# A graph network with a skip LSTM on one core: a new order of jobs on every engine, and fp32 operands in the edge part of the last iteration

## Chip, cores and metric

The kernel runs on one core of a Trainium2 chip. The metric is the device time of one execution in microseconds (us); lower is better. The engines are TensorE (PE in the profile, its weight loads PEld), VectorE (DVE), ScalarE (ACT), GpSimd (POOL) and SyncE (SP), which here only issues transfers.

## What is computed

`x` is 16 x 512 x 128, `adj` 512 x 512, all float32. Cut to what matters:

```python
h = relu(einsum('ts,bsh->bth', adj, x @ Wg0 + bg0))
h = relu(einsum('ts,bsh->bth', adj, h @ Wg1 + bg1))
for p in 1..4:                      # windows of p tokens, the last one replaced
    h[:, p-1::p] = lstm_last(Wih[p-1], Whh[p-1], bias, windows of p of h)
x = layernorm(x + h)
Xq, Xv = x @ W_lin.T, x @ W_val.T   # 4 heads of 32
e = sum(leaky_relu(Xq[src] + Xq[dst], 0.2) * a) + log(adj[src, dst] + 1e-8)
attn = softmax of e over the edges of one src      # 256 edges
y = segment_sum(attn * Xv[dst], src) @ W_out.T
out = layernorm(x + y)
```

## The kernel before

**Tiling.** Four iterations (i = 0 to 3), each on a group of four batches. Tokens are reordered on the host so that each LSTM step reads whole runs of columns. Products that must keep float32 accuracy are made of three fp32r products (`exact3`, L1009 to L1011: high x high, high x low, low x high); ACT writes the high half of an operand, DVE or POOL the low one. Some products are plain fp32, and leave two records each in the trace.

**Jobs.** Each engine walks a list that is written out by hand: `PE_ORDER`, `ACT_ORDER`, `DVE_ORDER`, `POOL_ORDER`, `SP_ORDER`. A word is one job, `i:` sets the iteration of those behind it, and on PE `@` gives the PSUM banks. Each engine runs its list strictly in order; a job waits on semaphore counts that are computed from the positions in the lists, so a job that has to wait holds up all behind it on its engine. PE also waits in `claim` until a bank's former holder has been read.

- `X` loads a batch and splits it (SP transfer, ACT L613 high, POOL L523 low, two buffers: a load waits for the split two batches back). `U`, `Z`, `Y`, `H` are the two graph layers: PE products, ACT and DVE copies and splits. `CA` splits `adj`, `W` sets up bias terms, `LW` splits the LSTM weights (ACT L601, DVE L890, POOL L527). `KEYS`, `P`, `E`, `EA`, `LN` sort the edges once and make the log term.
- `Lptk` is step t of the LSTM with window p, half k: PE makes its gates; on ACT `i`, `g`, `f`, `o` are the gates (L576), `TC` the tanh (L654), `R` the high half of the new state; on DVE `C` is the cell, `S` the state, `D` its low half (L840, L843).
- `N` (L1167) transposes chunk c of the result into PSUM, DVE adds it to the residual input (L925), `ST` takes statistics (L851 to L857), POOL raises to the power -1/2 in `RS` (L534) and scales the shift, ACT `A` normalises (L584).
- In iterations 0 to 2 `PUT` stores the rows to DRAM, `G` on POOL gathers the 512 edge end rows in four indirect transfers (L566), `GS` on DVE adds source and destination rows (L953), `GX` transposes. In the last iteration `SG` makes one-hot picks, and `GM0` to `GM2` and `GX` (L1022) multiply them with the normalised rows, whose halves `XH` and `XL` make.
- `Q` and `V` are the two projections of the edges, `SC` (L1201) the scores, `SCA` and `SCB` on DVE (L970 to L987) the segmented softmax, `AB` (L1208) spreads the weights, `MW` (L1216) is the product with `W_out`, `O` (L1227) sums the edges into nodes. `VT`, `RT`, `F`, `OUT` normalise and store. In the last iteration `O` begins with two products that put the residual into its bank (L1223), and DVE's `VT` reads that bank.

Of the kernel before, what the change touches and what calls it, by code (L numbers as in the profile page):

```python
# [69 lines left out]
def back(b, i, n):  # L70
# [6 lines left out]
    U0@0 U1@1 W@23 Z0@4 Z1@5 U2@6 Y0@7 Y1@0 U3@1 Z2@2 Z3@3 1: U0@4 0: P@5 Y3@6 H1@1 Y2@3 H0@0 H3@2 H2@7 E@51  # L77
    L102@643 L100@027 L101@643 L103@027 1: U1@1 Z0@5 0: L200@643 L201@027 1: Z1@5 Y0@4 0: LN@1 1: U2@6 0: L210@3205
    L211@1742 1: Y1@6 Z2@0 U3@3 Y2@5 0: L301@714 L300@206 1: Z3@3 2: U0@1 0: L311@5470 L310@2631 1: Y3@5 0:
    L321@4702 L320@6315 N0@4 L401@702 2: Z0@3 0: L400@165 2: U2@0 0: N1@7 N2@4 L411@2651 L410@7406 2: U1@2 0:  # L80
    L421@5147 2: Z1@0 0: L420@3612 2: U3@5 0: L431@4073 L430@6125 1: H1@0 H0@4 H2@7 H3@3 2: Y0@1 0: N3@6 2: Z2@2 1:
    L100@504 L101@736 L103@520 L102@471 L200@362 2: Y1@7 3: U0@4 2: Z3@3 Y2@5 3: U1@0 1: L201@176 L210@3425 0: GX0@1
    GX3@0 GX1@6 1: L211@7342 L301@510 3: Z0@6 0: GX2@7 2: Y3@3 0: Q0@4 3: Z1@2 0: V0@1 Q1@5 1: L300@067 L311@1243 0:
    SC@0 1: L310@7562 3: U3@1 1: L321@4350 3: U2@7 0: AB0@6 AB1@2 V1@4 1: L320@3501 L400@674 0: MW1@2 1: L401@530 0:
    MW0@1 1: L410@6472 0: O1@0 O2@3 1: L411@5146 0: O0@7 O3@2 1: L420@0351 L421@4672 L430@3051 N2@6 L431@4725 2:
    H2@0 H3@3 1: N0@1 2: H1@6 1: N1@7 2: H0@4 3: Y1@2 Y0@5 2: L100@013 3: Z2@7 2: L101@641 L103@036 1: N3@2 3: Z3@4
    2: L102@130 L200@261 L201@306 L210@1203 3: Y3@5 2: L211@4672 L301@103 3: Y2@5 1: GX0@6 GX2@4 GX1@7 GX3@2 2:
    L300@103 L311@6415 1: Q0@0 Q1@3 2: L310@2674 1: SC@1 V1@5 2: L321@0362 L320@7451 1: V0@2 AB0@0 AB1@7 2: L400@345
    1: MW0@6 MW1@1 2: L401@207 L410@3456 1: O2@0 O1@7 2: L411@1234 L420@5607 1: O3@2 2: L421@1346 1: O0@0 2:
    L430@5273 N1@1 L431@4602 N2@5 3: H0@7 H2@3 2: N3@1 3: H3@6 2: N0@4 3: H1@0 L100@527 L102@134 L101@605 L103@271  # L90
# [1199 lines left out]
```

## Time and profile before

| | us |
|---|---|
| median of 3 runs (lowest, highest) | 508.89 (508.08, 508.98) |
| the profiled execution, its own time | 505.43 |
| its span, first to last instruction | 503.6 |
| PE busy in the span | 453.4 (90%) |
| DVE, ACT, POOL busy | 383.8, 355.6, 93.2 |

Each iteration has a stretch of LSTM steps in which jobs of the graph layers of the next iteration and of the edge part of the former one stand between the steps. The first 57 us are set-up and graph layers of iteration 0, the last 37 us are the edge part of iteration 3 alone. A matmul record is longer than the distance to the next one, since they are pipelined.

### The profile page before, as it was taken

How to read it: one execution, taken by the hardware profiler on the slowest of the kernel's cores; microseconds unless marked ns; L12 is line 12 of the kernel's file. 1: busy time of each engine (PE TensorE's matmuls, PEld its weight loads, DVE VectorE, ACT ScalarE, POOL GpSimd, SP SyncE). 2: the span in 40 equal slices, each digit the busy share in tenths (PEclk: the TensorE clock that was granted, in tenths of full speed). 3: DMA queues.
4: the chain of work that ended last, by engine and by line, in shares of the span. 5: the costliest groups of instructions: out<-in, count | busy, mean ns of one | idle time of the engine just before them, and what ended most of it. 6: DMA issues, size and time to landing. Idle time of an engine off the chain costs nothing.

```text
span 503.6 us, 7621 instructions
## 1 busy us (share of the span) xinstructions
PE 453.4 (90%) x2524; PEld 391.6 (78%) x2524; DVE 383.8 (76%) x974; ACT 355.6 (71%) x733; POOL 93.2 (19%) x110
## 2 busy tenths in 40 slices
...
DMA packets 29386, 23.64 MB, mean 47 GB/s; under 512 B 2546, under 2 KB 25460, under 8 KB 29092
## 3 DMA queue, kind: packets, MB, share of 16 engines
...
HBM read 15.82 MB, written 7.34 MB: 46 GB/s over the span
## 4 chain that ended last, share of the span: by engine, by line
PE 55%; DVE 23%; ACT 11%; issue 5%; DMA 3%; POOL 2%; SPq 0%; POOLq 0%; DVEq 0%; ACTq 0%
PE ps L1009 10%; PE ps L1011 10%; PE ps L1010 10%; PE ps L1065 6%; PE ps L1061 5%; PE ps L1062 5%; ACT gates L576 5%; DVE stats L851 3%; PE ps L1156 2%; PE ps L1201 1%; DVE mv L854 1%; DVE rec L843 1%; DMA x_in<-x 1%; DVE cell L804 1%; DMA res<-adjT 1%
## 5 line engine op out<-in xcount | busy, mean ns | idle before, releaser
L576 ACT ACTIVATE gates<-ps,lbias 128x256 f32<-128x256 f32 (+3 forms) x312 | 160.4, 573 | 28.3 <-PE ps L1065 26.3
L534 POOL TENSOR_TENSOR rstd<-rstd,half_c 128x4 f32<-128x4 f32 x32 | 35.1, 1098 | 293.5 <-DVE rstd L857 293.5
L1009 PE MATMUL ps<-h_t,wl_s 128*128 128x256 f32 (+3 forms) x240 | 81.4, 339 | 1.6 <-DVE h_t L912 1.4
L1010 PE MATMUL ps<-h_t,wl_s 128*128 128x256 f32 (+3 forms) x240 | 79.6, 332 | 0.0
L1011 PE MATMUL ps<-h_t,wl_s 128*128 128x256 f32 (+3 forms) x240 | 79.6, 331 | 0.0
L1061 PE MATMUL ps<-rec,wl_s 128*128 128x256 f32 (+3 forms) x192 | 59.0, 314 | 2.3 <-ACT rec L666 1.4
L654 ACT ACTIVATE gates<-cell 128x512 f32<-128x512 f32 (+2 forms) x88 | 45.2, 523 | 21.1 <-DVE cell L805 15.7
L1065 PE MATMUL ps<-rec,wl_s 128*128 128x256 f32 (+3 forms) x192 | 53.6, 320 | 6.8 <-DVE rec L843 6.7
L1062 PE MATMUL ps<-rec,wl_s 128*128 128x256 f32 (+3 forms) x192 | 58.7, 312 | 0.0
L1009 PEld LDWEIGHTS ps<-h_t,wl_s 128*128 128x128 f32 x240 | 45.7, 191 | 7.4 <-DVE h_t L912 1.9
L584 ACT ACTIVATE res<-res,shift,rstd 128x128 f32<-128x128 f32 x108 | 44.5, 489 | 8.5 <-POOL shift L539 8.5
L1010 PEld LDWEIGHTS ps<-h_t,wl_s 128*128 128x128 f32 x240 | 45.8, 191 | 4.1
L1011 PEld LDWEIGHTS ps<-h_t,wl_s 128*128 128x128 f32 x240 | 45.7, 190 | 3.7
L1065 PEld LDWEIGHTS ps<-rec,wl_s 128*128 128x128 f32 x192 | 34.1, 191 | 10.4 <-DVE rec L843 8.7
L1061 PEld LDWEIGHTS ps<-rec,wl_s 128*128 128x128 f32 x192 | 36.5, 190 | 4.9 <-ACT rec L666 2.1
L1062 PEld LDWEIGHTS ps<-rec,wl_s 128*128 128x128 f32 x192 | 36.5, 190 | 1.5
L800 DVE TENSOR_TENSOR cell<-gates 128x512 f32<-128x512 f32 (+3 forms) x40 | 24.8, 621 | 10.0 <-ACT gates L576 9.7
L523 POOL TENSOR_TENSOR xs<-x_in,xs 128x512 fp32r<-128x512 f32 x16 | 21.0, 1318 | 59.8 <-ACT xs L613 59.8
L802 DVE TENSOR_TENSOR gates<-gates 128x256 f32<-128x256 f32 (+3 forms) x48 | 23.9, 497 | 10.7 <-ACT gates L576 10.4
L1009 PE MATMUL ps<-adj_s,xs 128*128 128x512 f32 x64 | 27.1, 423 | 5.0 <-POOL xs L523 5.0
L819 DVE TENSOR_TENSOR hf<-gates 128x512 f32<-128x512 f32 (+3 forms) x48 | 24.9, 537 | 8.7 <-ACT gates L654 8.3
L825 DVE TENSOR_TENSOR gates<-gates 128x256 f32<-128x256 f32 (+3 forms) x48 | 23.7, 493 | 6.6 <-ACT gates L654 3.4
...
## 6 DMA issues: line engine op xcount, KB each, us to landing
x_in<-x SPq DMA_DIRECT2D x16, 256.0 KB, 3.4
res<-x SPq DMA_DIRECT2D x16, 256.0 KB, 3.1
out<-res SPq DMA_DIRECT2D x16, 256.0 KB, 2.6
rows_d<-res SPq DMA_DIRECT2D x12, 256.0 KB, 2.6
res<-adjT SPq DMA_DIRECT2D x4, 256.0 KB, 5.7
...
```

The source lines that it names most:

```text
L534: pool.tensor_tensor(r, r, half_c[:, 0:1].broadcast_to([128, G]), ALU.pow).then_inc(S[done], 1)
L576: act.activation(gates[:, s, g, 0:w], gate_bank(p, t, k, i, g)[:, 0:w], ACT.Tanh if g == GG else ACT.Sigmoid, bias=lbias[:, 0, p - 1, g:g ...
L584: ins = act.activation(res[:, b, k, :], (out_sum(k, i) if n else res[:, :, k, :])[:, b, :], ACT.Identity, scale=rstd[:, k, b:b + 1], bias= ...
L654: act.activation(gates[:, s, GG, 0:w], cell[:, s, 0:w], ACT.Tanh).then_inc(S["tanh_done"], 1)
L800: TT(c, g[:, GI, :], g[:, GG, :], ALU.mult).then_inc(S["cell_ready"], 1)
L819: ins = TT(piece(to, u, p), piece(o, u, p), piece(c, u, p), ALU.mult)
L1009: mm(o, l[HI], r[HI], start=start, stop=False)
L1010: mm(o, l[HI], r[LO], start=False, stop=False)
L1011: return mm(o, l[LO], r[HI], start=False, stop=stop)
L1061: mm(o[n], weights(m, p, todo[n])[HI], new[HI], start=(t == 0), stop=False)
L1062: mm(o[n], weights(m, p, todo[n])[LO], new[HI], start=False, stop=False)
L1065: mm(o[n], weights(m, p, todo[n])[HI], new[LO], start=False, stop=True).then_inc(S["gate_full"], 1)
```

## The change

All five order lists are new. In the last iteration four things are different. The edge columns are stored in fp32 in the tile of `hf` by one copy each, two batches by ACT and two by DVE, in place of a high half by ACT and then a low half by DVE for all four. `Q` and `V` are one plain fp32 product each, with the unsplit weights `wq_s` that one more transfer of 128 KB brings in at the start, ahead of `wf_s` on SP. PE adds the log term to the bank of the scores by an fp32 product with the identity, and DVE no longer adds it. The residual is put into the output banks by four jobs `OX`, which stand ahead of the edge part instead of within `O`. The banks of the last gathers come free by ACT or DVE, as the copy is made.

```diff
 x1_s = zs
+x1_s, edge_32 = zs, hf
+sp.dma_start(wq_s[:, :, :].rearrange("p n d -> p (n d)"), w_gnn[:, 2 * D:4 * D]).then_inc(S["ld_wf"], 16)
 # ACT, GX
-act.activation(edge_x[:, HI, b, :], edge_bank(job), ACT.Copy).then_inc(S["gx_hi"], 1)
+to = edge_32[:, b, :] if i == last else edge_x[:, HI, b, :]
+act.activation(to, edge_bank(job), ACT.Copy)\
+    .then_inc(S["gx_hi"], 1)
 # DVE
+elif kind == "GX" and i == last:
+    b = int(at)
+    dve.wait_ge(S["gx_full"], N["gx_full"][at, i])
+    dve.tensor_copy(edge_32[:, b, :], edge_bank(job)).then_inc(S["gx_ready"], 1)
...
-link(TT(s0, bank(("SC", "", i))[0:16, 0:E], log_b[:, :], ALU.add))
+scores = bank(("SC", "", i))[0:16, 0:E]
+if i != last:
+    link(TT(s0, scores, log_b[:, :], ALU.add))
+    scores = s0
 # PE, Q and V
+if i == last:
+    pe.wait_ge(S["gx_hi"], N["gx_hi"][str(2 * k), i])
+    pe.wait_ge(S["gx_ready"], N["gx_ready"][str(2 * k + 1), i])
+    mm(bank(job).rearrange("p (b e) -> p b e", b=2), wq_s[:, n, :],
+       edge_32[:, 2 * k:2 * k + 2, n * E:(n + 1) * E], start=True, stop=True)\
+        .then_inc(S["v_full" if n else "q_full"], 1)
+    continue
 # PE, SC
+if i == last:
+    pe.wait_ge(S["log_done"], 1)
+    mm(bank(job)[0:16, 0:E], ident[0:16, 0:16], log_b[:, :], start=True, stop=False)
+elif kind == "OX":
+    c = int(at)
+    if c == 3:
+        pe.wait_ge(S["x1_rest"], 2)
+    else:
+        pe.wait_ge(S["x1_low"], N["x1_low"][at, i])
+    for hl in (HI, LO):
+        mm(bank(job), ident_r[:, :], x1_s[:, hl, c, :], start=(hl == HI), stop=False)
 # PE_ORDER, its end
-    GM0@1057 GM1 GM2 GX2 GX1 GX0 GX3 Q0@2 Q1@6 V1@4 V0@3 SC@5 AB1@0 AB0@1 MW1@7 MW0@2 O1@4 O0@6 O2@3 O3@5
+    L430@6704 OX1@2 GM0@5167 N3@0 OX0@4 GM1 GM2 OX2@3 GX1 GX3 GX0 GX2 OX3@0 Q0@1 Q1@7 V1@5 V0@6 SC@1 AB0@7 AB1@5
+    MW1@6 MW0@1 O1 O2 O0 O3
```

The order moves jobs in the whole program. Three places follow.

POOL in the first 60 us; the `xs` rows split a batch of x, the `wl_s` row is the LSTM weights. Before:

```order
12 L523 ISA
13 L523 TENSOR_TENSOR xs<-x_in,xs 128x512 x4
14 L527 TENSOR_TENSOR wl_s<-gates,wl_s 128x2048
15 L523 TENSOR_TENSOR xs<-x_in,xs 128x512 x3
16 L550 DMA idx<-place_t,idx 128x1 x4
```

The same place in the changed kernel:

```order
12 L529 ISA
13 L529 TENSOR_TENSOR xs<-x_in,xs 128x512 x5
14 L533 TENSOR_TENSOR wl_s<-gates,wl_s 128x2048
15 L529 TENSOR_TENSOR xs<-x_in,xs 128x512 x3
16 L556 DMA idx<-place_t,idx 128x1 x4
```

The first batch of iteration 1 is now split ahead of the LSTM weights. On ACT its high half moves ahead of the weights too, and the first batch of iteration 0 ahead of the last two quarters of `adj`.

DVE around the sum of the gathered rows (`GS`, `rows<-rows`) in iteration 1. Before, behind the steps `L210` and the cell of `L211`:

```order
394 L802 TENSOR_TENSOR gates<-gates 128x512
395 L804 TENSOR_TENSOR cell<-gates,cell 128x512
396 L805 TENSOR_TENSOR cell<-cell,gates 128x512
397 L953 TENSOR_TENSOR rows<-rows 128x512 x2
398 L819 TENSOR_TENSOR hf<-gates 128x512
```

And in the changed kernel:

```order
367 L808 TENSOR_TENSOR cell<-gates 128x512
368 L848 TENSOR_TENSOR h_t<-hf,h_t 128x512
369 L907 TENSOR_TENSOR ps<-ps,br_t 128x512
370 L827 TENSOR_TENSOR hf<-gates 128x512
371 L961 TENSOR_TENSOR rows<-rows 128x512 x2
372 L808 TENSOR_TENSOR cell<-gates 128x512
373 L848 TENSOR_TENSOR h_t<-hf,h_t 128x512
```

It now stands among the states of the first LSTM (`S101` ahead of it, `C103`, `D101` and `C200` behind it).

PE at the end, from the last transposes on (`ident,hf`). Before:

```order
1964 L1167 MATMUL ps<-ident,hf 128x128 x8
1965 L1022 MATMUL ps<-us,zs 128x512 x32
1966 L1009 MATMUL ps<-edge_x,wa_s 128x512
1967 L1010 MATMUL ps<-edge_x,wa_s 128x512
1968 L1011 MATMUL ps<-edge_x,wa_s 128x512
```

And in the changed kernel:

```order
1964 L1251 MATMUL ps<-zs,ident_r 128x512 x2
1965 L1037 MATMUL ps<-us,zs 128x512 x8
1966 L1182 MATMUL ps<-ident,hf 128x128 x4
1967 L1251 MATMUL ps<-zs,ident_r 128x512 x2
1968 L1037 MATMUL ps<-us,zs 128x512 x16
1969 L1251 MATMUL ps<-zs,ident_r 128x512 x2
1970 L1037 MATMUL ps<-us,zs 128x512 x8
1971 L1251 MATMUL ps<-zs,ident_r 128x512 x2
1972 L1211 MATMUL ps<-hf,wq_s 128x512 x4
1973 L1223 MATMUL ps<-log_b,ident 16x256
1974 L1226 MATMUL ps<-rows,a_blk 16x256 x4
```

`N2` is gone from this place (it now stands two LSTM steps earlier, with its sum and statistics on DVE ahead of the last cells), `GM0` and `OX1` stand ahead of `N3`, and twelve fp32r products of `Q` and `V` are four fp32 ones.

## Rows read from the trace of the kernel before

**Rows 1.** Page, part 1: busy time and share of PE.

```profile
PE 453.4 (90%) x2524; PEld 391.6 (78%) x2524; DVE 383.8 (76%) x974; ACT 355.6 (71%) x733; POOL 93.2 (19%) x110
```

**Rows 2.** Busy by stretch: length, each engine's busy us, granted clock, DMA share, GB/s.

```profile
57.40:148.00 90.60, 89.97 (x529) 80.39 (x530) 70.32 (x166) 75.81 (x154) 19.44 (x19) 1.00 0.13 42
...
253.00:370.00 117.00, 107.38 (x619) 93.71 (x618) 98.45 (x281) 90.64 (x195) 20.38 (x28) 0.99 0.18 52
...
449.00:466.00 17.00, 11.67 (x76) 9.76 (x74) 15.47 (x60) 12.29 (x30) 9.04 (x12) 1.00 0.23 63
466.00:503.60 37.60, 19.32 (x80) 14.28 (x80) 21.66 (x70) 12.65 (x26) 4.63 (x7) 0.81 0.09 28
```

**Rows 3.** Timeline of PE, first 58 us: start, length, [idle before <-releaser].

```profile
11.20 0.79 PE L1009 MATMUL ps<-adj_s,xs 128*128 128x512 f32 x1 [2.13 <-POOL xs L523]
...
30.85 0.47 PE L1009 MATMUL ps<-us,wg_s 128*128 128x512 f32 x1 [1.18 <-DVE us L895]
...
35.60 0.76 PE L1009 MATMUL ps<-adj_s,xs 128*128 128x512 f32 x1 [2.84 <-POOL xs L523]
...
57.36 0.48 PE L1009 MATMUL ps<-h_t,wl_s 128*128 128x512 f32 x1
```

**Rows 4.** Timeline of ACT, DVE, POOL and SP, first 35 us; page: load's us to landing.

```profile
9.18 1.13 ACT L613 ACTIVATE xs<-x_in 128x512 fp32r<-128x512 f32 x2
...
31.59 2.72 DVE L740 CAST ident_r<-ident 128x128 fp32r<-128x128 f32 x1
...
28.56 5.67 POOL L527 TENSOR_TENSOR wl_s<-gates,wl_s 128x2048 fp32r<-128x2048 f32 x1 [7.34 <-ACT wl_s L601]
...
22.61 20.57 SPq L441 DMA_DIRECT2D x_in<-x  x5
...
x_in<-x SPq DMA_DIRECT2D x16, 256.0 KB, 3.4
```

**Rows 5.** Waits of PE: total, times, longest; first 253 to 370 us, then 370 to 456.

```profile
PE ps L1061 <- ACT h_t L663: 4.8, 2, 2.6
PE ps L1065 <- DVE rec L843: 2.3, 1, 2.3
...
PE ps L1187 <- DVE rows L953: 2.3, 1, 2.3
PE ps L1208 <- DVE attn L987: 2.2, 1, 2.2
```

**Rows 6.** Timeline, DVE in iteration 2: last residual sum, sum of the gathered rows.

```profile
365.64 0.69 DVE L925 TENSOR_TENSOR res<-res,ps 128x512 f32<-128x512 f32 x1 [0.36 <-PE ps L1167]
...
383.77 1.29 DVE L953 TENSOR_TENSOR rows<-rows 128x512 f32<-128x512 f32 x2
```

**Rows 7.** The chain that ended last, from 455 us: start, us, what.

```profile
471.83 0.23 PE ps L1010
...
474.55 1.90 PE ps L1201 x8
...
476.47 0.42 DVE sm L970
...
483.20 0.43 DVE attn L987
...
492.09 0.90 DVE stats L851 x4
```

**Rows 8.** Timeline, all engines, from the last LSTM product on.

```profile
456.57 0.28 PE L1065 MATMUL ps<-rec,wl_s 128*128 128x256 f32 x1
...
459.51 0.72 PE L1167 MATMUL ps<-ident,hf 128*128 128x128 f32 x4 [2.17 <-DVE hf L819]
...
464.68 2.12 DVE L864 TENSOR_SCALAR res<-res,mv,rstd 128x128 f32<-128x128 f32 x4 [1.12 <-POOL rstd L534]
...
468.69 2.07 ACT L688 ACTIVATE edge_x<-ps 128x512 fp32r<-128x512 f32 x4 [1.43 <-PE ps L1022]
469.33 2.49 DVE L958 TENSOR_TENSOR edge_x<-ps,edge_x 128x512 fp32r<-128x512 f32 x4 [1.61 <-ACT edge_x L688]
```

More of the change, by code:

```diff
@@ L76 @@
 PE_ORDER = """
[L77 to L90, printed above, removed]
-    L200@340 L201@526 2: GX3@1 GX2@7 GX0@3 GX1@4 3: L210@5026 L211@1453 L301@072 2: Q0@6 Q1@4 V1@1 V0@5 3: L300@370
@@ new lines @@
+    L311@5436 0: SC@1 1: L310@7024 L321@5360 3: U0@1 U3@7 0: AB1@2 AB0@5 1: L320@3640 0: MW1@1 MW0@2 1: L401@536
+    L400@740 3: Z0@1 0: O2@2 O3@5 O1@3 O0@4 1: L411@7601 3: U2@5 1: L410@2367 L421@4012 L420@3674 N2@0 L431@1236
+    N0@5 L430@0742 2: H3@1 1: N1@3 2: H1@6 1: N3@5 2: H0@0 H2@2 3: Y1@7 Y0@4 2: L100@315 L102@602 L103@714 L101@356
+    3: Z2@0 2: L200@273 L201@561 1: GX3@4 GX0@7 GX1@3 GX2@2 3: Z3@6 2: L210@5167 L211@5461 1: Q1@3 Q0@7 V0@0 2:
+    L301@254 3: Y3@6 1: SC@1 2: L300@307 3: Y2@2 1: V1@5 2: L311@4037 1: AB1@1 AB0@6 2: L310@3054 1: MW0@7 MW1@2 2:
@@ new lines @@
+    L321@6301 1: O3@5 2: L320@4723 1: O1@6 O2@0 2: L401@157 L400@423 1: O0@6 2: L411@1572 L410@4036 L421@1572
+    L420@4036 N2@5 L431@1720 N0@4 L430@3651 N1@7 3: H2@2 2: N3@0 3: H1@4 H3@6 H0@3 L100@517 L101@024 L102@635
+    L103@170 L200@246 2: GX0@3 GX1@5 GX3@1 GX2@2 3: L201@476 L210@5142 L211@7605 2: Q0@1 Q1@4 3: L301@237 2: V1@6
+    SC@0 V0@5 3: L300@134 L311@2765 2: AB0@1 AB1@0 3: L310@3276 2: MW0@5 MW1@4 3: L321@1302 2: O1@7 3: L320@6541 2:
+    O2@3 O0@0 3: L400@276 L401@541 2: O3@3 3: L411@2670 N1@5 L410@4132 L421@6705 N2@4 N0@1 L420@3670 L431@2513
```

153 lines of the change are left out of this document (78 added, 75 removed).

## The prediction

> **What bounds the kernel now.** I read the page's busy shares first, then busy time by stretch, then PE's timeline and waits, and last the chain from 455 us. PE is busy 90% of the span and its work is nearly the same in both kernels, so the question is only where PE stands still [rows 1]. The stretches answer it. From 57 to 148 us PE is busy 90.0 of 90.6 us: nothing is to be had there. From 253 to 370 us it is idle 9.6 of 117 us, from 449 to 466 us 5.3 of 17, and in the last 37.6 us it works 19.3 us, partly at the low clock (granted 0.81 in the mean) [rows 2]. In the first 57 us it waits 2.1, 1.2 and 2.8 us at three places [rows 3]. So there are three parts: the start, the middle (57 to 457 us), and the tail behind the last LSTM product, where no other work is left and every step is latency.
>
> **Start.** (a) PE's first product waits for POOL's split of the first batch, which stands behind ACT's four quarters of `adj`; it comes at 11.20 [rows 3], and ACT's copy of the batch at 9.18 [rows 4]. Now two of the four quarters stand behind that copy. A copy of this size takes some 0.65 us, so PE starts 1.3 us earlier, and its own need for the third quarter comes only after six products. 1.3 us gained. (b) The wait of 1.2 us at 30.85 is PE having run out of ready jobs. Now `Z0`, `U2`, `Z1`, `Y0`, `U3`, `Y1`, `Z2`, `H0` each have the ACT and DVE steps of their input two jobs behind them; followed with 0.6 us for each ACT or DVE step of 512 columns I find no wait here. 1.2 us gained. (c) The wait of 2.8 us at 35.60 is `U0` of iteration 1, whose split on POOL stands behind the 5.67 us of `LW` [rows 4]; ACT's part of it stands behind `LW` as well. Both now come ahead of it. The price is that ACT may wait for this transfer: SP issues it behind the bias split at 22.61 [rows 4]. With `W` ahead of `U1` on PE and DVE that split is done some 4 us earlier, and the batch lands at about 24 us by the 3.4 us of such a load [rows 4]. ACT would stand still from 21.5 to 23.5 us, while PE has `U2` and `Z1` to do. 2.8 us gained. (d) Behind that wait the first six products come every 0.43 us (35.60 to 38.29) where later ones take 0.23 [rows 7]: the low one of the two clock levels, 1.2 instead of 2.4 GHz, after 2.8 us without work. 1.2 us gained if the wait is gone. (e) Lost: `KEYS` now starts at about 37.4 us on DVE, and `Z0` of iteration 1, the PE job behind `H2`, needs DVE's `U0` behind it. In the trace a cast of 128 columns took 2.72 us, and it ended as POOL's long split did (28.56 + 5.67 against 31.59 + 2.72) [rows 4]. By hand POOL is now busy with `LW` and two batches until 38.5 us, so `KEYS` ends at 41.2 and PE waits 0.9 us.
>
> By the Trainium skill ("SBUF — State Buffer", the section on the shared port pair) a DVE cast and a GpSimd operation exclude each other for the whole instruction. By that rule the trace agrees here, and without it (e) would be 0 instead of 0.9 us.
>
> 1.3 + 1.2 + 2.8 + 1.2 - 0.9 is 5.6 us. The replay, which also loses the small waits between 39 and 57 us (0.3 us at 48 among them), puts the first LSTM product at 55.1 us instead of 57.36 [rows 3], with four jobs of iteration 1 (`Z0`, `U2`, `Y0`, `Z2`, 12 + 3 + 3 fp32r products at 0.23 us and one 0.9 us job, 5.0 us) already done: 7.3 us. I take 6.3 us, between the two; bounds 4.5 and 7.5.
>
> **Middle.** PE's work is the same, so only waits count. Gone or smaller: the two waits for a new LSTM state in iteration 2 and around `L400`, 4.8 us [rows 5], since the four `GX` (1.8 us), and later three `O` (2.8 us), now stand ahead of the steps that wait; the 2.3 us in front of `L430`, which was DVE's low half coming late behind the sums of `O` and `VT`, now done earlier; and the 2.3 us for the sum of gathered rows in iteration 2. That is up to 9.4 us. Of the last I count nothing: the step behind it needs ACT, which has 4 x 3 gates, 4 tanh and 4 copies of 512 columns to do there. New: the score-to-weights path. DVE's own chain is 7.3 us (tail: from 476.47 to 483.63 [rows 7]), and in iteration 1 the row of five further DVE jobs now between `SCA` and `SCB` adds 3 us, while PE has only 6.8 us of work (`L300`, `Y2`, `V1`, `L311`) before `AB1`: a wait of about 3 us where there was none. In iteration 2 PE has 5.9 us there and waits 2.4 us; it waits 2.2 already [rows 5]. Without `O` between them the steps of `L4` in iterations 1 and 2 lose some 0.5 to 1 us each at four or five places, 3 to 4 us together, by the like of the waits of 0.6 to 1.1 us at 445 to 455 us. So -7 and +7: 0, with bounds of -4 and +4.
>
> `GS` is a wait that has moved ahead of other work on DVE. In iteration 2 it ran 18.1 us behind the last residual sum [rows 6]. Now DVE reaches it some 18 us behind `N3` in all three iterations, with `C103` or `C102` queued behind it. It should wait 0 to 3 us, and PE has 3.7 to 6 us of `GX`, `U` and `Z` work to cover that. I count 0.
>
> **Tail.** Let T be the end of the last LSTM product (456.85) [rows 8]. Before: `N3` starts at T+2.7, the normalisation `A3` at T+7.8, the scores end at 474.55 + 1.90, which is T+19.6, and DVE's addition of the log term ends at T+20.0 [rows 7, 8]. Now:
> - `N3`. The output gates, tanh and states need about 2 us; `OX1` and `GM0` (10 products, 2.3 us) stand before `N3`, so it starts at T+2.4. They cost nothing beside that path.
> - `A3`. `N2`'s sum and statistics (about 2 us on DVE) are no longer between; sum 0.6, statistics 1.5, POOL 1.0: T+6.5. That is 1.3 us gained. The four instructions of `A3` took 2.12 us beside POOL's `XL2`, and four would take 1.65 without; `XL2` is now over by T+5.0.
> - Edge columns. ACT took 2.07 and DVE 2.49 us for them one after the other, DVE 0.6 us behind ACT [rows 8]. Now each has two copies, beside each other. `GX1` is out at T+9.1; the last copy ends at T+11.4, `Q0` starts at T+10.95, since `OX3` (0.46 us) stands before it; before it was T+14.5.
> - `Q` and `V`. Three fp32r products are 0.69 us [rows 7]. The nearest fp32 rows are the scores: eight records of 256 columns in 1.90 us [rows 7], so 0.95 us for two records of 512. I take 0.87, four passes at full clock without the start; bounds 0.7 and 1.9 (the low clock). `Q1`'s copy, scale and maximum on ACT and DVE end at T+14.1. But PE has `V1`, `V0` and the log product (0.45 us) before the scores: T+14.8. So the fp32 form costs 0.7 us here. The scores end at T+16.75.
> - The log addition of 0.42 us [rows 7] is gone, so DVE starts the scans at T+16.75 and not at T+20.0: 3.3 us gained; bounds 1.5 and 4.5.
> - From there to the end the chain is unchanged. The residual products of `O` bring 0: DVE's four statistics jobs, from 492.09 on [rows 7], follow each other without a gap every 1.5 us, and PE needs 1.4 us for one output even with its residual products. `MW` stays at the low clock, behind 7 us in which PE has no work.
>
> The transfer of 128 KB at the start delays those behind it by some 0.35 us at 390 GB/s; ACT's wait for batch 2 is covered by PE's `U1`. 0.
>
> **The sum** is -6.3 + 0 - 3.3 = -9.6 us. The profiled execution's own 505.43 us (span 503.6) would be 495.8. The median of the runs, 508.89, is 3.46 us above the profiled one; with the same distance the forecast is 499.3.
>
> **Rivals.**
> 1. The middle gains as well: the waits of rows 5 go, and the new one at `AB1` is small because DVE gets to its jobs sooner. For it: DVE has room before 449 us. Against: each list is strict. 5 us more: 494.3. Chance 0.17.
> 2. The start is given back. The filling work done early is missing between the first LSTM steps of iteration 0, and ACT and DVE (75.8 and 70.3 of 90.6 us there [rows 2]) become the bound. For it: the first six LSTM steps need 17.7 us of ACT against 12.5 of PE. Against: `U0` of iteration 2 is pulled forward into the gap. 5 us: 504.3. Chance 0.13.
> 3. The tail gains only 1 us, because `Q` and `V` run at the low clock after the wait for `A3` (4 x 0.9 us more, half of it on the path): 501.6. Chance 0.10. That the log term and residual "early" shorten nothing is already in the sum.
> 4. Slower: the gather. `GS` blocks DVE, and with it the LSTM, in three iterations. In the forecast the rows come 18 to 21 us behind `N3`. From about 25 us on, 3.7 us beyond PE's cover in each, the three waits eat the 9.6 us and 1 more. At 26 us, if `A3` on ACT and `PUT` on SP are each held up by 3 to 4 us, it is 4 us more: 511. Chance 0.06.
>
> **How the numbers follow.** The forecast has 0.50 (own range 497 to 501.5), the rivals 0.46, and 0.04 is left for no change. Differences under 0.2% (1 us) a measurement of this kernel can hardly tell from none, so faster 0.89, same 0.04, slower 0.07. The range of 8 in 10 runs from 494.0 (rival 1, half of it beyond) to 504.5 (rival 2).
>
> **What would show it.** Right: PE's first adjacency product at about 9.9 us, no wait for POOL beyond 0.5 us in the first 57 us, the first LSTM product at about 55 us; `N3` 2.4, `A3` 6.5 and the scores' end 16.8 us behind the last LSTM product; a wait of 2 to 4 us before `AB` in iterations 1 and 2. Wrong: DVE idle for over 4 us before the sum of the gathered rows, ACT in one unbroken run with PE waiting in 57 to 148 us, fp32 products of `Q` at over 0.6 us a record.

## The result and the profile after

| | before | changed |
|---|---|---|
| median, us | 508.94 | **493.36** |
| lowest to highest of 4 runs | 508.08 to 509.0 | 492.91 to 494.99 |
| the profiled execution | 505.43 | 493.16 |
| its span, mean granted clock | 503.6, 0.975 | 491.4, 0.969 |

The ratio is 0.9704, with a 95% interval of 0.9679 to 0.9728. The change gains 15.6 us and not the 9.6 forecast: the time is 5.9 us below the forecast and 0.6 us below the lower end of the range.

Page of the changed kernel, part 1 (answers to [rows 1]): PE's work is the same, the span is shorter.

```profile
PE 455.1 (93%) x2522; PEld 392.8 (80%) x2522; DVE 376.8 (77%) x971; ACT 356.2 (72%) x732; POOL 93.9 (19%) x110
```

Busy by stretch of the changed kernel, the stretches moved with the jobs (answers to [rows 2]; same columns, the granted clock is the 1.00, 0.97, 1.00, 0.75):

```profile
55.80:142.60 86.80, 85.29 (x504) 76.09 (x505) 67.10 (x160) 72.97 (x149) 19.16 (x18) 1.00 0.13 40
247.00:361.00 114.00, 107.55 (x610) 93.95 (x609) 96.19 (x269) 90.73 (x194) 18.76 (x26) 0.97 0.16 47
440.70:456.90 16.20, 14.76 (x88) 12.06 (x87) 13.12 (x50) 10.29 (x25) 7.56 (x8) 1.00 0.01 2
456.90:491.40 34.50, 16.35 (x61) 10.52 (x59) 18.13 (x61) 10.84 (x22) 4.62 (x7) 0.75 0.10 30
```

In the third PE now works 14.8 of 16.2 us where it worked 11.7 of 17. In the second it still stands for 6.5 us, and its clock there has fallen from 0.99 to 0.97.

Timeline of PE at the start (answers to [rows 3]): first adjacency product, the wait for `KEYS`, first LSTM product.

```profile
9.90 0.80 PE L1024 MATMUL ps<-adj_s,xs 128*128 128x512 f32 x1 [0.84 <-POOL xs L529]
...
43.64 0.46 PE L1024 MATMUL ps<-us,wg_s 128*128 128x512 f32 x1 [0.56 <-DVE us L903]
...
55.77 0.48 PE L1024 MATMUL ps<-h_t,wl_s 128*128 128x512 f32 x1
```

Waits of PE, 247 to 361 us, then 361 to 448 us (answers to [rows 5]; line 1233 is `AB`, "issue" at line 1024 is `L411`):

```profile
PE ps L1233 <- DVE attn L1002: 2.6, 1, 2.6
PE ps L1024 <- issue: 2.1, 1, 2.1
...
PE ps L1233 <- DVE attn L1002: 3.0, 1, 3.0
PE ps L1024 <- issue: 1.9, 1, 1.9
...
PE ps L1202 <- DVE rows L961: 0.2, 1, 0.2
```

Of the four waits of [rows 5] for a new state or the gathered rows 0.2 us is left. The two for the weights of the edges stand first, and `L411` has a new one in iterations 2 and 3.

The clock behind such waits: before, behind `L430` of iteration 2,

```profile
349.00:352.00 3.00, 2.69 (x12) 2.69 (x13) 2.44 (x14) 1.62 (x4) 0.86 (x1) 0.51 0.59 175
```

and in the changed kernel, behind `L411` of iteration 3:

```profile
427.00:430.00 3.00, 3.00 (x14) 2.92 (x15) 2.93 (x16) 1.82 (x6) 0.43 (x1) 0.50 0.49 149
```

The chain that ended last, from `N3` on (answers to [rows 7, 8]):

```profile
449.97 0.73 PE ps L1182 x4
...
454.20 1.12 DVE res L872 x4
...
458.46 3.49 PE ps L1211 x8
461.95 0.53 PE ps L1223 x2
462.48 1.84 PE ps L1226 x8
464.35 0.69 DVE sm L986
...
473.42 3.77 PE ps L1241 x16
```

**Where the 12.2 us between the two spans came from.** `L102`, the first LSTM product, starts 1.59 us earlier with the 5.0 us of other jobs done: **the start gained 6.6 us** (forecast 6.3). The last LSTM product ends at 447.41 and not at 456.85; less the 6.6 us that leaves **2.85 us for the middle** (forecast 0). From there to the end of the span it is 43.99 us and not 46.75: **the tail gained 2.76 us** (forecast 3.3). These parts hang on the short profile of the kernel before: held against its second one (e1 below) they are 7.8, 3.7 and 3.1 us.

### The profile page after: what moved, and what is told of

It reads as the page before. It is cut to its first block, busy times and chain, and to the rows that moved or that the text cites. A ratio compares the mean times of both kernels' runs of the same rounds, so it can differ in the third digit from the quotient of the medians.

```text
span 491.4 us, 7616 instructions
## 1 busy us (share of the span) xinstructions
PE 455.1 (93%) x2522; PEld 392.8 (80%) x2522; DVE 376.8 (77%) x971; ACT 356.2 (72%) x732; POOL 93.9 (19%) x110
## 4 chain that ended last, share of the span: by engine, by line
PE 66%; DVE 15%; ACT 9%; issue 4%; DMA 3%; POOL 1%; POOLq 0%; SPq 0%; DVEq 0%; ACTq 0%
PE ps L1024 12%; PE ps L1026 11%; PE ps L1025 11%; PE ps L1080 6%; PE ps L1076 6%; PE ps L1077 6%; ACT gates L582 5%; PE ps L1171 2%; DVE stats L859 2%; PE ps L1241 2%; DMA x_in<-x 2%; PE ps L1257 2%; PE ps L1226 1%; DMA res<-adjT 1%; PE ps L1182 1%
## 5 line engine op out<-in xcount | busy, mean ns | idle before, releaser
L540 POOL TENSOR_TENSOR rstd<-rstd,half_c 128x4 f32<-128x4 f32 x32 | 34.0, 1064 | 223.9 <-DVE rstd L865 223.9
L1076 PE MATMUL ps<-rec,wl_s 128*128 128x256 f32 (+3 forms) x192 | 60.2, 320 | 0.9 <-DVE rec L830 0.9
L1077 PE MATMUL ps<-rec,wl_s 128*128 128x256 f32 (+3 forms) x192 | 59.7, 317 | 0.0
L1080 PE MATMUL ps<-rec,wl_s 128*128 128x256 f32 (+3 forms) x192 | 53.7, 320 | 1.8 <-DVE rec L851 1.7
L1076 PEld LDWEIGHTS ps<-rec,wl_s 128*128 128x128 f32 x192 | 37.2, 194 | 3.3 <-DVE rec L830 1.4
L1080 PEld LDWEIGHTS ps<-rec,wl_s 128*128 128x128 f32 x192 | 34.7, 193 | 4.7 <-DVE rec L851 3.0
L1077 PEld LDWEIGHTS ps<-rec,wl_s 128*128 128x128 f32 x192 | 37.2, 194 | 1.4
L810 DVE TENSOR_TENSOR gates<-gates 128x256 f32<-128x256 f32 (+3 forms) x48 | 23.7, 494 | 11.4 <-ACT gates L582 11.4
L851 DVE TENSOR_TENSOR rec<-gates,rec 128x256 fp32r<-128x256 f32 (+3 forms) x48 | 25.5, 532 | 4.5 <-ACT rec L672 3.3
L833 DVE TENSOR_TENSOR gates<-gates 128x256 f32<-128x256 f32 (+3 forms) x48 | 25.0, 522 | 4.2 <-ACT gates L660 2.9
```

Of the source, the lines that this page charges most:

```text
L540: pool.tensor_tensor(r, r, half_c[:, 0:1].broadcast_to([128, G]), ALU.pow).then_inc(S[done], 1)
L833: TT(gates[:, s, GF, 0:w], gates[:, s, GO, 0:w], gates[:, s, GG, 0:w], ALU.mult)\
L851: TT(rec[:, s, LO, 0:w], gates[:, s, GF, 0:w], rec[:, s, HI, 0:w].bitcast(f32), ALU.subtract).then_inc(S["h_ready"], 1)
L1076: mm(o[n], weights(m, p, todo[n])[HI], new[HI], start=(t == 0), stop=False)
L1077: mm(o[n], weights(m, p, todo[n])[LO], new[HI], start=False, stop=False)
L1080: mm(o[n], weights(m, p, todo[n])[HI], new[LO], start=False, stop=True).then_inc(S["gate_full"], 1)
```

## The experiments

For each kernel: the edit, what was expected, what was measured. The differences in us are those of the ratios to the kernel before, times 508.9. In the diffs of orders only the moved words stand.

### The spread of the kernel before

**e1: the kernel before once more**, without an edit.

> The kernel before, unchanged, profiled once more. Its profiled execution took 505.43 us and its four timed ones 508.1 to 509.0, while the changed kernel's profiled execution (493.16) lies among its timed ones (492.9 to 495.0). Theory A: executions of the kernel before fall into two groups about 3 us apart, and the profile on which the prediction rests was one of the short group; then this profile gives 508 to 509 us and shows about 3 us more wait of PE at one or two places. Theory B: the profiler shortens this kernel; then the profile gives 505.4 again while the timed runs stay at 508.9. If A is right, 3.3 of the 6.0 us by which the forecast missed lie in that profile and in the distance that was added to it, and 2.7 in the middle of the program.

Ratio 1.0004 (0.9979 to 1.0029), median 508.73, from 506.73 to 510.83. The profiled execution took 508.83 us, so theory B fell. Of theory A the short execution holds and the two groups don't: there is a spread of some 4 us, and the execution profiled first is below all ten. Busy by stretch of the first profile of the kernel before:

```profile
36.00:42.00 6.00, 6.00 (x25) 4.46 (x25) 5.72 (x15) 2.20 (x4) 1.34 (x2) 0.80 0.25 87
284.00:287.00 3.00, 2.10 (x9) 1.39 (x9) 2.87 (x7) 3.00 (x8) 0.00 (x0) 1.00 0.27 87
387.00:390.00 3.00, 3.00 (x10) 2.42 (x9) 3.00 (x6) 3.00 (x7) 0.00 (x0) 0.50 0.00 0
```

and of the second (508.83 us):

```profile
36.00:42.00 6.00, 5.94 (x14) 4.17 (x14) 5.25 (x13) 1.64 (x3) 1.33 (x1) 0.53 0.24 87
284.00:287.00 3.00, 3.00 (x8) 2.34 (x7) 2.93 (x7) 3.00 (x8) 0.00 (x0) 0.50 0.01 3
387.00:390.00 3.00, 1.84 (x17) 1.88 (x18) 2.77 (x5) 3.00 (x7) 0.00 (x0) 1.00 0.02 5
```

The long waits stand in the same places in both and have the same length but for the first (2.8 and 3.4 us, before `U0` of iteration 1). What differs is whether the clock falls behind them, and for how long: 0.80 against 0.53 behind that first one, which puts jobs back by 1.5 to 2.3 us; 1.00 against 0.50 behind a wait for a new state at 282 us; 0.50 against 1.00 behind the one for the gathered rows at 385 us. Between the first and the last LSTM product the clock is low in two stretches in the first profile and in four in the second. So the time of the one profiled execution was not typical, and with it not the 3.46 us that I carried over. The Trainium skill, page "TensorE: Matmul & The Clock Gate", section "What's actually happening", says of a kernel's start that the number of products at the low clock varies between runs of one kernel. The two profiles show the like at 36 us and later.

**e10: products whose result nobody reads**, ahead of three waits of the kernel before.

```diff
+for _ in range({("U", "0", 1): 12, ("AB", "1", 2): 9, ("AB", "1", 3): 29}.get((kind, at, i), 0)):
+    mm(bank(job), adj_s[:, HI, 0, 0:128], adj_s[:, HI, 0, :], start=True, stop=True)
```

> The kernel before with products whose result nobody reads in front of three waits of TensorE: 12 before U0 of iteration 1 (wait 2.8 us), 9 before AB1 of iteration 2 (2.4 us) and 29 before AB1 of iteration 3 (7.5 us). The waits stay, the clock should not fall behind them. Theory A (the difference between this kernel's executions is how long the clock stays low behind such waits): the median falls by the 1.2, 0.5 and 2 us of low clock in the profiled execution and by 2 us more of the distance to the median, about 504, and the runs lie within 2 us of each other. Theory B (the distance has another cause): 3.5 us less, about 505.5, with the spread of 4 us unchanged.

Ratio 0.9973 (0.995 to 0.9995): 1.4 us, less than either theory, and the spread stays (505.0 to 510.3). Its windows:

```profile
36.00:42.00 6.00, 5.20 (x25) 3.90 (x26) 5.76 (x15) 2.20 (x4) 1.37 (x1) 1.00 0.26 87
449.00:453.00 4.00, 4.00 (x26) 3.92 (x26) 3.38 (x11) 3.08 (x8) 1.39 (x2) 0.71 0.62 184
```

The clock holds at 36 us, where the fill stands. Up to the scan it is low at four places that have no fill: behind waits of 2.7 and 2.5 us at 327 and 351 us, among the last LSTM steps and at `N3`. So the spread does not hang on the three filled waits alone. How much of it each of the others carries is open.

### The start

**e9: one move of the change, in the kernel before**: POOL splits batch 0 of iteration 1 ahead of the LSTM weights.

```diff
 # POOL_ORDER
-X0 X1 X2 X3 LW 1: X0 X1 X2
+X0 X1 X2 X3 1: X0 0: LW 1: X1 X2
```

> The kernel before with one job moved: POOL splits batch 0 of iteration 1 ahead of the LSTM weights. Theory A (the terms of the start): the wait of 2.8 us of U0 at 35.6 us goes, and with it the low clock behind it (1.2 us in the profiled execution, more in others); part is given back, since the DVE cast of KEYS and the LSTM weights come later: 3 to 4 us less, about 505. Theory B (the mirror of the late split in the changed kernel, which cost 8.3 us): the start is worth more than its terms, since executions differ in how long the clock stays low behind this wait: 6 to 8 us less, about 502.

Ratio 1.0024 (1.0006 to 1.0042): 1.2 us **slower**. Both theories fell. Timeline of e9, POOL, DVE and PE:

```profile
31.66 4.60 POOL L527 TENSOR_TENSOR wl_s<-gates,wl_s 128x2048 fp32r<-128x2048 f32 x1
...
31.80 4.55 DVE L740 CAST ident_r<-ident 128x128 fp32r<-128x128 f32 x1
...
39.71 1.19 PE L1109 MATMUL ps<-res 1*128 1x256 f32 x2 [3.98 <-DVE res L749]
```

ACT's list was left as it was, so ACT's half of the batch still comes behind ACT's `LW`, and POOL's `LW` starts at 31.66 and not at 28.56. `U0` no longer waits. But POOL's `LW` now runs beside the first cast of `KEYS`; the cast of 128 columns takes 4.55 us where it took 2.72 [rows 4], ends 0.1 us behind `LW`, and `P`, the next job on PE, waits 4.0 us instead. So the 2.8 us and the 1.2 us of clock could not be had by this move on POOL alone (with ACT's half as well it was not tried): in the changed kernel they come together with `KEYS` six DVE jobs behind DVE's `LW` (before, two) and `P` behind `Z0`. There the cast takes 1.26 us. By the Trainium skill ("SBUF — State Buffer", section "Who interferes with whom") a cast in one of DVE's 2-port modes and a GpSimd operation exclude each other for the whole instruction. The new row agrees, as the row ahead of the prediction did.

**e2: the same move undone in the changed kernel**, on ACT and POOL.

```diff
 # ACT_ORDER
-Z0 1: X0 0: U2 Z1 Y0 LW U3
+Z0 U2 Z1 Y0 LW 1: X0 0: U3
 # POOL_ORDER
-X3 1: X0 0: LW 1: X1
+X3 LW 1: X0 X1
```

> The changed kernel, but with the split of the LSTM weights (ACT and POOL) ahead of the first batch of iteration 1 again. Theory start: POOL has that batch ready only at about 37.2 us (LSTM weights on ACT until 30.3, POOL 5.7 us more, then 1.3), PE wants it at 33.0, so it waits 4 us, makes some products at the low clock (1.3 us), and the wait of 0.7 us for DVE at 43.6 us disappears behind it: 493.4 + 4.7 = 498.1, 497 to 499. Rival: the early lead is absorbed later by ACT and DVE between the first LSTM steps, and putting it back costs less than 2 us: 493.4 to 495.4.

Ratio 0.9866 (0.9836 to 0.9897): 8.2 us slower, more than either theory has. Timeline and one window of e2:

```profile
38.92 0.77 PE L1024 MATMUL ps<-adj_s,xs 128*128 128x512 f32 x1 [4.98 <-POOL xs L529]
...
31.25 6.30 POOL L533 TENSOR_TENSOR wl_s<-gates,wl_s 128x2048 fp32r<-128x2048 f32 x1 [8.29 <-ACT wl_s L607]
...
36.00:42.00 6.00, 3.08 (x7) 2.48 (x8) 0.00 (x0) 0.00 (x0) 4.00 (x3) 0.52 0.19 70
```

A wait of 5.0 us and behind it a clock of 0.52: `U0` of iteration 1 starts 5.9 us late and the next job 7.9 us late. The wait for `KEYS` then takes up 0.8 us of it, and no more is made up in the 450 us that follow: the last LSTM product ends 8.3 us late.

**e15: the first batch behind all of `adj` on ACT**, as before.

```diff
 # ACT_ORDER
-CA0 CA1 X0 CA3 CA2 X1 W
+CA0 CA1 CA3 CA2 X0 X1 W
```

> The changed kernel with ACT's copy of the first batch behind all four quarters of the adjacency matrix, as before. The prediction's term (a): PE's first product comes 1.3 us later and nothing of it is made up: 1.3 us slower, about 494.7. Rival: the later waits of the start (KEYS at 43.6 us) take it up, since PE then comes later to them: 0.3 to 0.6 us slower.

Ratio 0.9757 (0.9731 to 0.9783): 2.7 us slower (the theory of the terms has 1.3). The first product comes at 11.73 instead of 9.90:

```profile
11.73 0.80 PE L1024 MATMUL ps<-adj_s,xs 128*128 128x512 f32 x1 [2.67 <-POOL xs L529]
```

That is 1.8 us, since ACT also waits for the last quarters of the matrix to arrive and its copy of the batch starts at 9.66 and not at 7.88 us. `W`, the next job, is late by 2.6: all twelve products of `U0` come every 0.43 us, where in the changed kernel the last of them come every 0.23. Against the kernel before, the first product did move by the 1.3 us of term (a), from 11.20 to 9.90; in this experiment the last quarters were copied 0.5 us later than there. So the term had the right size for the first product and nothing for the clock behind it.

### The middle

**e4: the weights of the edges of iterations 1 and 2 behind `L310`**, the LSTM step of the iteration after, where they are nearly ready.

```diff
 # PE_ORDER (iteration 2; the like in 3)
-L311@4037 1: AB1@1 AB0@6 2: L310@3054 1: MW0@7
+L311@4037 L310@3054 1: AB1@1 AB0@6 MW0@7
```

> The changed kernel, but the two products that spread the softmax weights in iterations 1 and 2 (AB1, AB0) stand behind the LSTM step L310 instead of ahead of it. In the changed kernel PE waits 2.8 and 3.1 us there for DVE, and L310 behind it takes 6.2 and 5.2 us instead of 3.8, since the clock has dropped. Theory: both waits and the slow products go, and what is won stays won, since PE is the bound: 11 us at most; part of it comes back as a wait of MW or L321 for the step behind; I expect 486 (484 to 489). Rival: the LSTM states are late anyway and the wait only moves: 492 to 494.

Ratio 0.9876 (0.9831 to 0.992): 8.8 us **slower**; both theories fell. Timeline and windows of e4, iteration 2:

```profile
304.98 0.42 PE L1076 MATMUL ps<-rec,wl_s 128*128 128x344 f32 x1 [2.50 <-ACT rec L672]
...
311.64 0.55 PE L1241 MATMUL ps<-wf_s,rows 128*128 128x128 f32 x1 [2.85 <-DVE rows L1007]
...
304.00:312.00 8.00, 4.17 (x24) 3.77 (x25) 4.62 (x10) 2.55 (x6) 0.00 (x0) 0.93 0.00 0
312.00:316.00 4.00, 4.00 (x19) 4.00 (x19) 2.86 (x6) 2.20 (x6) 0.00 (x0) 0.50 0.01 4
```

In the changed kernel the wait at `AB` gives ACT the time to finish the state that `L310` reads, and `L310` gives DVE the time to finish the rows that `MW` reads. Moved ahead, `L310` waits itself, and `MW` waits after `AB`. One wait of 2.8 us has become two, with a low clock behind the second.

**e5 and e6: fill the wait, don't move it.** Products that nobody reads go ahead of `AB`: 10, 11 and 27 in iterations 1, 2 and 3 (e5), or 27 in iteration 3 alone (e6). They keep PE busy, and the waits stay.

```diff
+for _ in range({("1", 1): 10, ("0", 2): 11, ("0", 3): 27}.get((at, i), 0)):
+    mm(bank(job), ident_r[:, :], adj_s[:, HI, 0, :], start=True, stop=True)
 pe.wait_ge(S["attn_ready"], i + 1)
```

> The changed kernel, with products that compute nothing (identity times a quarter of adj, into the bank that is overwritten next) in front of PE's wait for the softmax weights: 10 in iteration 1, 11 in iteration 2, 27 in iteration 3, at 0.23 us each as long as the wait. Theory clock: in the changed kernel the products behind these waits run at the low clock level (L310 takes 6.2 and 5.2 us instead of 3.8, MW 3.77 instead of 1.95, AB 0.78 instead of 0.5), which costs about 2.4, 1.4 and 2.1 us; without idle time ahead of them the clock stays up: 493.4 - 5.9 = 487.5 (486 to 489), and the executions lie closer together. Rival: the low clock has another cause, or the slow stretches lie beside ACT and DVE work that is no faster: 492.5 to 494.

> As the run before, with the 27 products of iteration 3 alone. Theory clock: 2.1 us, so 491.3 (490.5 to 492), the waits of iterations 1 and 2 as in the changed kernel. Rival: 493 to 494.

e5: 0.9602 (0.9576 to 0.9628), **489.66 us**, 5.2 us faster than the changed kernel and 0.7 us above the expected range. e6: 0.9652 (0.9633 to 0.9671), 2.6 us faster, as expected. Busy by stretch of the changed kernel, `L310` in iteration 2 and `AB`, `MW` in the tail:

```profile
304.00:308.00 4.00, 3.85 (x13) 3.65 (x14) 3.94 (x9) 0.49 (x1) 0.00 (x0) 0.50 0.00 0
308.00:312.00 4.00, 4.00 (x21) 4.00 (x21) 1.33 (x4) 2.17 (x5) 0.00 (x0) 0.68 0.00 0
...
471.00:478.00 7.00, 4.95 (x20) 4.42 (x20) 2.18 (x5) 1.19 (x2) 0.00 (x0) 0.51 0.00 0
```

of e5:

```profile
304.00:308.00 4.00, 3.98 (x25) 3.85 (x26) 3.97 (x8) 1.74 (x4) 0.00 (x0) 1.00 0.00 0
308.00:312.00 4.00, 4.00 (x32) 4.00 (x32) 3.69 (x9) 3.03 (x8) 0.00 (x0) 1.00 0.01 4
```

and of e6:

```profile
471.00:478.00 7.00, 3.95 (x26) 3.07 (x25) 3.89 (x8) 1.19 (x2) 0.00 (x0) 1.00 0.01 2
```

In the changed kernel `L310` takes 6.2 us behind its 2.8 us wait and 5.2 us behind the one of iteration 2's weights; at the high level it takes 3.8. So in this profile a wait of 3 us on PE costs 4.5 to 5.2. In the tail `MW` takes 3.77 us in the changed kernel and 2.02 in e6. In e5's own profile it takes 3.07: the clock still fell there once, around the waits after `AB`, so the fill doesn't hold it up in every execution. e5 is the fastest version that was found.

**e7: e5 with fewer products in iteration 3 (20) and the scores ahead of `V1` and `V0`**.

```diff
-Q0@1 Q1@7 V1@5 V0@6 SC@1 AB0@7
+Q0@1 Q1@7 SC@5 V1@1 V0@6 AB0@7
```

> A candidate: the filling products at all three places (10, 11 and 20), and in the last iteration the scores ahead of the value products V1 and V0, which then lie in the wait for the softmax. The prediction held that V1, V0 and the log product (2.3 us) stand between the last maximum of Q1 (DVE ends at 461.65) and the scores (462.41). Theory: the scores come 0.7 us earlier, on top of the clock: 486.8 (485 to 488.5). Rival: V's copies on ACT now collide with the exponential and give the 0.7 us back: 487.5, as the first run.

0.9613 (0.9595 to 0.963): 489.85 us, no gain over e5. Timeline of e7, DVE:

```profile
465.04 0.68 DVE L992 TENSOR_TENSOR_SCAN sm<-seg,sm 16x256 f32<-16x256 f32 x1 [2.50 <-ACT sm L709]
```

This is the expected rival. The scans start 0.7 us earlier behind the last LSTM product, but ACT's list still has the copies of `V1` and `V0` ahead of the exponential. They now come late, and DVE waits 2.5 us for the exponential where it waited 0.5. From the first scan to `AB` it is 8.8 us, in the changed kernel 6.8.

**e13: one move of the middle undone**: the four `GX` of iteration 2 behind `L211`, on PE, ACT and DVE.

```diff
 # PE_ORDER
-2: L200@273 L201@561 1: GX3@4 GX0@7 GX1@3 GX2@2 3: Z3@6 2: L210@5167 L211@5461 1: Q1@3
+2: L200@273 L201@561 3: Z3@6 2: L210@5167 L211@5461 1: GX3@4 GX0@7 GX1@3 GX2@2 Q1@3
```

> The changed kernel with one move of the middle undone: in iteration 2 the four GX (1.8 us on PE) stand behind L211, as before, and no longer ahead of L210, on PE, ACT and DVE. Theory A (the prediction's terms): the wait of 2.3 us for the new state at the second half of L201 and L210 comes back, less what was already small: 1.8 to 2.3 us slower, about 495.4. Theory B (waits cost their low clock too, and the path to the weights gets longer, since the edge columns come 8 us later and AB1 of that iteration waits 2.8 us already): 4 to 7 us slower, about 499.

0.9839 (0.9812 to 0.9865): 6.9 us slower, theory B. Timeline of PE and two windows of e13:

```profile
275.70 0.50 PE L1024 MATMUL ps<-us,wg_s 128*128 128x512 f32 x1 [1.37 <-ACT gates L582]
...
294.42 0.77 PE L1024 MATMUL ps<-edge_x,wa_s 128*128 128x512 f32 x1 [2.80 <-DVE edge_x L970]
...
272.00:280.00 8.00, 6.41 (x22) 4.47 (x21) 7.52 (x14) 7.37 (x14) 0.00 (x0) 0.82 0.00 1
288.00:296.00 8.00, 5.20 (x29) 4.28 (x28) 5.25 (x8) 4.11 (x8) 0.00 (x0) 0.88 0.00 0
```

1.8 us of filling work in the wrong place is a wait of 1.4 us with its clock (`L211` starts 1.6 us late), one of 2.8 us for the halves of the edge columns, with its clock again (`V0` 7.6 us late), and the whole is still there at the end.

**e14: one output product between the steps of `L4`** (`O2` of iteration 1 behind `L400`, its statistics behind `S400`).

```diff
 # PE_ORDER
-1: O1@6 O2@0 2: L401@157 L400@423 1: O0@6 2: L411@1572
+1: O1@6 2: L401@157 L400@423 1: O2@0 O0@6 2: L411@1572
 # DVE_ORDER
-2: C401 1: VT2 2: D320 R401 S401 C400 D401 1: O0 2: S400 R400
+2: C401 D320 R401 S401 C400 D401 1: O0 2: S400 1: VT2 2: R400
```

> The changed kernel with one output product of the edge part (O2 of iteration 1, 0.9 us on PE) moved between the first steps of the LSTM with window 4 (behind L400 of iteration 2) and its statistics on DVE behind S400. Theory A (the prediction: without O between the steps of L4 each waits longer): the wait of 2.2 us in front of L411 shrinks by 0.9 us or more: 0.9 to 1.5 us faster, about 492.2. Theory B (that wait is DVE's: sums and statistics of the outputs stand ahead of the state): moving one job by a few places changes nothing, within 0.3 us of 493.4.

0.9740 (0.9724 to 0.9755): 1.8 us slower, the interval just touching that of the changed kernel. The profiled execution is the slowest of the six (497.95, median 495.24), so its rows show the way of the loss and not its size. Timeline of e14, PE and ACT:

```profile
326.89 0.36 PE L1024 MATMUL ps<-h_t,wl_s 128*128 128x256 f32 x1 [0.73 <-issue]
...
337.86 0.38 PE L1076 MATMUL ps<-rec,wl_s 128*128 128x256 f32 x1 [2.40 <-DVE rec L830]
...
332.38 1.65 ACT L590 ACTIVATE res<-res,shift,rstd 128x128 f32<-128x128 f32 x4 [3.43 <-POOL shift L545]
```

The first step is as theory A has it: `L411` waits 0.7 and no longer 2.1 us and starts 2.0 us earlier. But ACT's list was left as it was. Its normalisation of that output stands ahead of the next gates, and the statistics it needs now come later: ACT stands for 3.4 us, the LSTM behind it, and `L420` is 2.9 us late. So an output between the steps does shorten the step's wait; whether it gains once ACT's job is moved too wasn't tried. **e16**, the same move on e5, repeats the loss:

> The kernel of e5 (products whose result nobody reads ahead of the AB waits of iterations 1, 2 and 3, 489.7 us there) with the move of e14. If e14 gains, the two add up: about 488.5. If e14 is worth nothing, 489.7.

0.9686 (0.9668 to 0.9705), 492.82 us, against 0.9602 for e5: 4.3 us slower, and here the intervals are apart.

### The tail

**e8: `N2` with its sum and statistics behind the last LSTM product**, `OX1` and `GM0` behind `N3`.

```diff
 # PE_ORDER
-L421@6705 N2@4 N0@1 L420@3670 L431@2513 L430@6704 OX1@2 GM0@5167 N3@0
+L421@6705 N0@1 L420@3670 L431@2513 L430@6704 N2@1 N3@0 OX1@2 GM0@5167
 # DVE_ORDER
-D421 N2 S420 R420 D420 ST2 C431 C430 S431 S430 N3
+D421 S420 R420 D420 C431 C430 N2 S431 S430 ST2 N3
```

> The changed kernel, but at the end of the last iteration N2 with its sum and statistics stands behind the last LSTM product again, as before the change, and OX1 and GM0 behind N3. Theory: DVE has N2's sum and statistics (about 2 us) between the last states and N3's statistics again, and PE waits for the states where GM0 was: the normalisation of the last rows starts 1.3 to 2 us later behind the last LSTM product, 493.4 + 1.5 = 494.9 (494.4 to 495.6). Rival: the gain of the tail comes from elsewhere (the log term and the earlier start of the gathers): 493 to 494.

0.9782 (0.9763 to 0.9801): 4.0 us slower. Chain of e8:

```profile
448.27 1.31 issue
449.58 0.85 PE ps L1182 x4
...
451.29 2.90 PE ps L1037 x8
```

and its timeline, DVE at `A3`:

```profile
457.04 1.11 DVE L872 TENSOR_SCALAR res<-res,mv,rstd 128x128 f32<-128x128 f32 x4 [3.89 <-POOL rstd L540]
```

`N3` comes 0.4 us earlier, and the scan still starts 2.8 us late. Two paths are longer, and they end together. On PE the eight products of `GM0` stand behind `N3`, at a lower clock (2.90 us, in the changed kernel 1.82). And `A3` starts at 457.04 and not at 454.20: `N2`'s statistics come later, and with them ACT's normalisation and POOL's `XL2`, which stands ahead of `RS3` in POOL's list. The gathers then start 2.8 us late, when both are done. What covers a wait has to stand ahead of it; but this experiment can't say which of the two moves the tail owes its gain to.

**e3: halves and three fp32r products for `Q` and `V`** in the last iteration, as before, all else changed.

```diff
-to = edge_32[:, b, :] if i == last else edge_x[:, HI, b, :]
+to = edge_x[:, HI, b, :]
-if i == last:
-    ...
-    mm(bank(job).rearrange("p (b e) -> p b e", b=2), wq_s[:, n, :],
-       edge_32[:, 2 * k:2 * k + 2, n * E:(n + 1) * E], start=True, stop=True)\
-        .then_inc(S["v_full" if n else "q_full"], 1)
-    continue
```

> The changed kernel, but in the last iteration edge columns are split again into a high half by ACT and a low half by DVE for all four batches, and Q and V are three fp32r products each; everything else stays. Between the last gather products and the scores the kernel before took 6.0 us from the end of the first gathered batch to the first score product (468.55 to 474.55), the changed one 6.0 as well (456.46 to 462.41). Theory of a wash: what the two copies beside each other win, the longer fp32 products of Q1, V1, V0 take back, so 493.4 within 0.5 us. Rival (the prediction's own count, which gave the fp32 form a gain): the serial copies cost about 1.5 to 2 us: 495 to 495.5.

0.9732 (0.9699 to 0.9765); the interval holds the changed kernel's ratio. In its profile the scan starts at 464.54, in the changed one at 464.35: at that point the new number format, the most visible part of the change, is worth 0.2 us. The times alone, 1.4 us apart, would leave room for up to some 3.

**e11: the log term added by DVE. e12: each residual job right ahead of its `O`.**

```diff
 # e11
-if i == last:
...
-    mm(bank(job)[0:16, 0:E], ident[0:16, 0:16], log_b[:, :], start=True, stop=False)
+link(TT(s0, scores, log_b[:, :], ALU.add))
 # e12
-OX1@2 GM0@5167 N3@0 OX0@4 GM1 GM2 OX2@3 GX1 GX3 GX0 GX2 OX3@0 Q0@1
+GM0@5167 N3@0 GM1 GM2 GX1 GX3 GX0 GX2 Q0@1
...
-MW1@6 MW0@1 O1 O2 O0 O3
+MW1@6 MW0@1 OX1@2 O1 OX2@3 O2 OX0@4 O0 OX3@0 O3
```

> The changed kernel with the log term of the last iteration added by DVE again, behind the scores, and no fp32 product for it on TensorE. The DVE addition took 0.42 us; the product takes 0.45 us ahead of the scores, on the path too, since Q1's maximum is done before. Theory A (by the rows): the two nearly cancel, 0 to 0.4 us slower, about 493.6. Theory B (the product is hidden beside ACT and DVE, as the prediction's gain of 0.4 us has it): 0.4 to 0.5 us slower.

> The changed kernel with each of the four residual jobs OX directly ahead of its O, as in the kernel before. The prediction gives their early place no value: 0, about 493.4. Rival: two of them (OX0, OX2) fill TensorE between N3 and the gathers, so without them it waits longer there, and the eight products at the low clock (0.4 us each) come behind the 7 us wait: 1 to 1.5 us slower, about 494.6. Second rival: the products in front of O cover the 1.7 us wait for the edge columns, so the clock is high sooner: 0.3 us faster.

Both 0.9715 (0.9691 to 0.9739, 0.9693 to 0.9736), 0.6 us above the changed kernel and within its interval. From the end of the last LSTM product to the scan it is 16.94 us in the changed kernel, 16.83 in e11 and 16.91 in e12. Neither part is worth anything up to the scan.

## Why the prediction was wrong, point by point

- **The number handed over was wrong first.** "The median of the runs is 3.46 us above the profiled one; with the same distance the forecast is 499.3": the changed kernel's median is 0.2 us above its profile. That is 3.3 of the 5.9 us missed. The profile of before was a short execution out of a spread (e1), not a fixed distance below the median. The sum of the parts, held against the profile alone, missed by 2.6 us (495.8 against 493.2), and that is the middle.
- **The middle was counted at 0 and gained 2.85 us.** This is the step of the sum that failed. Waits of PE over 0.4 us there, each measured as the distance between two products less what their form takes at the full clock, add up to 22.4 us before and 16.1 after. The low clock costs 3.1 us before and 6.2 after. That is 3.2 us less, of which `N2`, now within the middle, takes some 0.4. The new waits for the weights were near in size (2.8 and 3.1 us, said 3 and 2.4). What failed:
  - the sum of the gathered rows. I gave its 2.3 us no value, because ACT is needed behind it. PE now waits 0.2 us for it. With the other waits for a new state in iteration 2 (2.3, 1.1 and 2.7 us) and `L430`'s (2.5), 11.1 us of old waits went, not 7;
  - "Without `O` between them the steps of `L4` in iterations 1 and 2 lose some 0.5 to 1 us each at four or five places, 3 to 4 us together": in iteration 1 no step has such a wait, in iteration 2 it is 2.2 us at `L411` and 0.7 at one other. The size is near, the places and with them the reason are not. In iteration 3, where I had none, `L411` waits 2.1 us as well;
  - against it, a wait of the middle was priced at its length. The two old waits for `L430` and for the gathered rows had also cost 1.6 us each of low clock, which went with them. The new ones cost 2.9 and 1.6 us of it behind `AB` and 1.7 behind `L411` of iteration 3.
- **The start**: 6.6 for 6.3 us, and the wait for `KEYS` 0.7 for 0.9 us. It is right in part by luck: the terms gave 5.6 us and the replay job by job 7.3, and 6.3 was taken between them. The terms are not separate gains, as the list had them. (a) undone costs 2.7 us (e15). (c) and (d), tried by POOL's half of the move alone, are worth less than nothing in the kernel before (e9), and are 8 us to lose in the changed one (e2). One sign was missed by a little: the first product still waits 0.84 us for POOL, where no wait over 0.5 was to be left.
- **The tail**: 2.76 for 3.3 us. `N3` at T+2.56 (said 2.4), `A3` at T+6.79 (6.5), `Q0` at T+10.89 (10.95), scores at an end at T+16.9 (16.75). The fp32 product takes 0.87 us as estimated (3.49 for four). The rest is behind the scan: the 16 products of `MW` are 3.77 us and not 3.45, with a little more of the low clock. Rival 3, the low clock at `Q` and `V`, didn't come: `GX` and `OX3` run right up to them. That the log term and the residual bring nothing up to the scan, as the sum had it, is what e11 and e12 show. To the format the sum gave a gain: copies beside each other, which bring `Q0` forward, against 0.7 us for the longer products. e3's profile has 0.2 us in all: with the halves the first product of `Q` starts at 458.61, with the fp32 columns at 458.30, and then three fp32r products take 0.69 us where the fp32 one takes 0.87. So the tail's gain lies in the jobs around `N3` (e8).
- **Rival 1** (the middle gains as well, 5 us) is the case that came, by half of its size and by half of its reason: the old waits went, but the new one at `AB1` is not small. Rivals 2 and 4 did not come: ACT is busy 73.0 of 86.8 us behind 55.8 us and PE waits for nothing over 0.9 us there, and DVE finds the rows ready.
- **What no experiment shows.** The 2.85 us of the middle are read from two profiles, and the clock that differs from one execution to the next is in them. Of its moves only one group was undone (e13).
